# One 512-column product for context and its rest, with the two halves added on VectorE

### Which function is being tuned?

```python
# x: (4, 256, 256) f32, ctx: (4, 1601, 256) f32
h = layernorm(x)
scores = einsum('bsd,bmd->bsm', h, ctx) / 16          # 256 x 1601 for each batch
attn = softmax(where(mask, scores, -1e30))
readout = einsum('bsm,bmd->bsd', attn, ctx)           # the weighed sum
x = x + tanh(g_xattn) * where(any(mask), readout, 0)
h = layernorm(x)
y = fp8dot(gelu(fp8dot(h, w_gating[0])) * fp8dot(h, w_gating[1]), w_linear)
return x + tanh(g_ffn) * y
```

### What was edited?

The two products with `pT_hi` of each context piece become one of 512 columns: high by high lands in columns 0 to 255 of `pv`, high by rest in columns 256 to 511. The products with `pT_lo` stay. VectorE adds the two halves of `pv` to `xs` in two instructions, the second waiting for the first.

```diff
             def add_attention(j):
                 dve.wait_ge(fo_ready, dve_o[("O", j)])
                 dve.wait_ge(weighed, pe_weigh[("V", j, weighing(j)[-1])])
+                link(nc.vector.scalar_tensor_tensor(out=xs[:, j, :], in0=pv[:, D:2 * D], scalar=fo[:, j:j + 1],
+                                                    in1=xs[:, j, :], op0=ALU.mult, op1=ALU.add))
                 nc.vector.scalar_tensor_tensor(out=xs[:, j, :], in0=pv[:, 0:D], scalar=fo[:, j:j + 1],
                                                in1=xs[:, j, :], op0=ALU.mult, op1=ALU.add).then_inc(pv_used, 1)
...
                 for t in range(t0, t1):
-                    for part in range(2):
-                        nc.tensor.matmul(pv[:, 0:D], pT_hi[0:parts, t, :], ctx[0:parts, t - t0, D * part:D * (part + 1)],
-                                         start=(g == first and t == t0 and part == 0), stop=False)
+                    nc.tensor.matmul(pv[:, :], pT_hi[0:parts, t, :], ctx[0:parts, t - t0, :],
+                                     start=(g == first and t == t0), stop=False)
```

### Where does the old version spend its time?

The page is one execution under the profiler, slowest core; times in us unless marked ns, Lnnn a source line. Parts: engine busy times, 40 slices in busy tenths (PEclk is TensorE's granted clock), DMA queues, the critical chain, the costliest instruction groups (busy, mean ns, idle before and its releaser), DMA issues.

```text
span 122.4 us, 2482 instructions
## 1 busy us (share of the span) xinstructions
PE 117.3 (96%) x824; PEld 101.2 (83%) x824; DVE 91.9 (75%) x210; ACT 90.6 (74%) x138; POOL 94.3 (77%) x71
## 2 busy tenths in 40 slices
PE   6979999999999999999999999999999999999990
PEld 4766889889899999999998999989988894454880
DVE  2277999767889697949999984975578967677751
ACT  4599988899379888966988986957894759756100
POOL 3089369699999999999999999999999976910000
PEclk9999999999999999999999999999999999999999
DMA  3999999999999999999154064320050000001054
GB/s 96 330 312 193 180 240 143 255 239 206 221 238 230 236 208 296 198 311 157 34 185 162 0 202 141 101 78 0 0 161 11 8 0 0 0 0 43 0 168 140
DMA packets 28969, 17.51 MB, mean 143 GB/s; under 512 B 19608, under 2 KB 28060, under 8 KB 28956
## 3 DMA queue, kind: packets, MB, share of 16 engines
q1 hardware_dynamic: 28952, 17.34, 61.5%
q10 hardware_dynamic: 4, 0.00, 0.0%
HBM read 16.29 MB, written 1.05 MB: 142 GB/s over the span
## 4 chain that ended last, share of the span: by engine, by line
PE 88%; DMA 5%; ACT 2%; SPq 1%; DVE 1%; issue 0%
PE pv L769 20%; PE ring L734 12%; PE pv L773 10%; PE scores L747 10%; PE scores L751 10%; PE scores L752 10%; PE scores L793 9%; PE ring L809 6%; DMA cn<-in_ctx_dram 5%; PE pv L793 1%; PE ring L793 1%; ACT chl_a L494 1%; PE ring L732 1%; DVE cTl_a L601 1%; ACT gate L542 0%; ACT x2T L528 0%
## 5 line engine op out<-in xcount | busy, mean ns | idle before, releaser
L479 ACT ACTIVATE pT_hi<-ring 128x512 fp32r<-128x512 f32 (+1 forms) x32 | 15.5, 513 | 11.6 <-PE ring L734 11.5
L601 DVE TENSOR_TENSOR pT_lo<-ring,pT_hi 128x512 fp32r<-128x512 f32 (+1 forms) x32 | 18.1, 580 | 5.2 <-ACT pT_hi L479 5.1
L421 POOL TENSOR_TENSOR chl_a<-cn,chl_a 128x1024 fp32r<-128x1024 f32 x8 | 19.2, 2404 | 1.1 <-ACT chl_a L494 1.1
L618 DVE CUSTOM_DVE_ANT_0 sp<-scores,bias 128x1024 f32<-128x1024 f32 (+1 forms) x16 | 15.6, 981 | 5.3 <-PE scores L752 4.6
L421 POOL TENSOR_TENSOR chl_b<-cn,chl_b 65x256 fp32r<-65x256 f32 (+1 forms) x8 | 13.3, 1661 | 7.3 <-ACT chl_b L494 7.2
L769 PE MATMUL pv<-chl_a,pT_hi 128*128 128x256 f32 x128 | 18.4, 286 | 0.0
L769 PEld LDWEIGHTS pv<-chl_a,pT_hi 128*128 128x128 f32 x128 | 16.4, 189 | 0.6 <-issue 0.3
L734 PE MATMUL ring<-ident,sp 128*128 128x128 f32 (+1 forms) x104 | 14.8, 272 | 0.0
L514 ACT ACTIVATE sp<-sp,nb,sc 128x1601 f32<-128x1601 f32 x8 | 13.8, 1726 | 1.3 <-DVE nb L626 1.1
L436 POOL TENSOR_TENSOR wq<-ws,wg 128x1024 bf16<-128x1024 f32 x6 | 14.3, 2390 | 0.5
L429 POOL TENSOR_TENSOR cTl_a<-cr,cTh_a 128x1024 fp32r<-128x1024 f32 x6 | 14.4, 2401 | 0.1
(11 more groups left out here) (81 smaller groups left out, 267.3 us busy)
## 6 DMA issues: line engine op xcount, KB each, us to landing
cn<-in_ctx_dram SPq DMA_DIRECT2D x12, 512.0 KB, 6.1
cb<-in_ctx_dram SPq DMA_DIRECT2D x36, 128.0 KB, 5.5
ws<-in_L_ffn_w_gating_dram SPq DMA_DIRECT2D x4, 512.0 KB, 6.5
ws<-in_L_ffn_w_linear_dram SPq DMA_DIRECT2D x2, 512.0 KB, 3.8
out_dram<-xs SPq DMA_DIRECT2D x8, 128.0 KB, 1.9
mrow<-in_mask_BxS_bk_dram SPq DMA_DIRECT2D x4, 200.1 KB, 5.9
xs<-in_x_dram SPq DMA_DIRECT2D x1, 512.0 KB, 5.3
cn<-in_ctx_dram SPq DMA_DIRECT2D x4, 65.0 KB
```

The costliest lines, as they stand in the source:

```text
L421: nc.gpsimd.tensor_tensor(chl(b, g)[0:parts, :, D:2 * D], cn[0:parts, t0:t1, :], chl(b, g)[0:parts, :, 0:D].bitcast(f32), ALU.subtract).th ...
L479: nc.scalar.activation(dst, bank_view(f, size), ACT.Copy, scale=-FOLD if f[0] == "X" else 1.0).then_inc(hi_ready, 1)
L601: nc.vector.tensor_tensor(dst, bank_view(f, size), hi.bitcast(f32), ALU.subtract).then_inc(freed, 1)
L618: nc.vector.tensor_tensor_reduce(out=sp[:, j % 2, cols], in0=banks[:, at_col:at_col + cols.stop - cols.start], in1=bias[:, b % 2, cols], s ...
```

### How long did it take before?

| what | value |
|---|---|
| time, median of 3 runs (range) | 124.03 us (123.87 to 124.36) |
| profiled execution: its time, its span | 124.17 us, 122.4 us |
| TensorE (PE) busy | 117.3 us, 96% of the span |
| TensorE weight loads (PEld) busy, beside the products | 101.2 us, 83% |
| VectorE (DVE) busy | 91.9 us, 75% |
| ScalarE (ACT) busy | 90.6 us, 74% |
| GpSimd (POOL) busy | 94.3 us, 77% |
| share of PE in the chain that ended last | 88% |
| of it: L769 (`pT_hi` products), L773 (`pT_lo` products) | 20%, 10% |
| granted TensorE clock | 0.998 of full |

### What did the forecast say?

TensorE was taken to bound the kernel where the change acts. Two unhidden add delays less the product saving, 0.5 + 0.5 - 0.25 = 0.75 us, gave 124.03 + 0.7 = 124.7 us, range 124.1 to 125.3 us.

### Did it help?

Slower: a run takes 0.64% more time than it did.

The change made the kernel slower by 0.64%: ratio 1.0064, 95% interval 1.0039 to 1.0090. Its median is 125.00 us (124.77 to 125.44, 6 runs), against 124.31 us (123.87 to 124.47, 6 runs) for the kernel before on the same chip. All runs of the changed kernel lie inside the forecast range except the slowest; the forecast was 124.7 us.

The account below looks back on a forecast made before the run.

Parts of the forecast that it names:

- TensorE bounds it, so that every hole comes through: Where the change acts, the chain of waits is almost unbroken TensorE products, so whatever TensorE saves or waits reaches the end.
- Saving of the product, 0.25 us (0.1 to 0.3): 104 fewer TensorE products with the same columns, 1 to 3 ns saved each; weight loads were already hidden.
- Tile 5's add delays the weighed sum of tile 6 by 0.5 us: Add ends at 86.72 us, sum starts at 86.91 with only short transposes ahead; it should start some 0.5 us later.
- The other six adds, tile 3's among them, are hidden: Each delays `pv` and `xs` some 0.53 us, hidden because TensorE has one or more microseconds of other work between tiles.
- Tile 7's add moves the end of its chain by 0.5 us, over the last normalisation and two gates of ScalarE without a gap: A 0.53 us delay moves normalisation, gates and the copy awaited by TensorE's second feed-forward half, some 0.5 us.

### Why was the prediction right in sign and size, and which steps of it missed?

The main cause is the second VectorE add, wherever VectorE's own queue or TensorE right behind it has less than half a microsecond to spare. With the wide product and no second add the kernel was faster than before (123.77 us, ratio 0.9967); with the old products and a second add alone it was slower (ratio 1.0126); with both, 1.0064. So over the product alone the second add costs 1.0064 - 0.9967 = 0.97%, 1.2 us (each of the two is known to about 0.25%), and the product gives back 0.33%, 0.4 us. With the second add kept only in tiles 2, 3, 5 and 7 the ratio was 1.0074; only in tiles 0, 1, 4 and 6, 0.9983.

Where the 1.2 us went is read by setting the chain of waits of the changed kernel beside that of the product alone, in stretches between the same instructions: +0.69 us up to the last transposes of tile 5, +0.50 us up to the end of the first products of the weighed sum of tile 6, -0.14 us given back before the first eight feed-forward products near 94 us, +0.25 us up to the second half of the feed-forward products, +0.04 us to the last add: 1.34 us in all in these two executions.

- **TensorE bounds it, so that every hole comes through.** Right: the 0.69 and 0.50 us reached the last add, less 0.14 us.
- **Saving of the product, 0.25 us (0.1 to 0.3).** Right in kind: the columns stay, and four wide products take 0.93 us where eight narrow ones took 0.94. From 35 us to the last add the product alone is 0.12 us shorter than before (84.13 for 84.25 us); by the medians' ratio it saves 0.16 to 0.66 us. Both agree with the term at its edges. The Trainium skill, "TensorE: Matmul & The Clock Gate", section "Wait — 56ns, not 53.3ns?", gives each product about 2.5 ns beyond its columns once the clock is up; the two traces' 1 to 3 ns per product removed agree with it.
- **Tile 5's add delays the weighed sum of tile 6 by 0.5 us.** Right: the sum began at 86.91 us, 0.19 us after the add had ended, and begins at 87.89 in the changed kernel, 0.05 us after the second add. Of the 0.50 us over the product alone, 0.40 lie ahead of the sum and 0.10 in its first products (1.19 for 1.08 us).
- **The other six adds, tile 3's among them, are hidden.** This step failed. It asked only whether TensorE has other work before it needs `pv` again, and not what stands behind the add in VectorE's own queue. Tile 3's add stands ahead of the copy that frees the ring bank for the transposes of tile 5. That copy had nothing to spare: before, it ended at 69.80 us and the weight loads of the transposes began at 69.85. In the changed kernel it ended 0.64 us later and the transposes started at 70.50 us instead of 69.92. With the second add in tile 3 alone the same hole appeared, 0.52 us in that stretch, and the ratio rose from 0.9967 to 1.0006 (each known to about 0.2%). VectorE came to tile 3's adds already 0.13 us late (65.77 for 65.64 us). Most of that comes from the adds of tiles 0 and 1 and not from tile 2's: counted from the transposes near 52.1 us, VectorE reached tile 3's add after 13.52 us with the product alone, 13.70 in the changed kernel, 13.71 with second adds in tiles 0, 1, 4 and 6, and 13.61 with them in tiles 2, 3, 5 and 7. Tile 1's add is not hidden either. It made VectorE late for a scaling of weights that GpSimd waits for; from 50 us on GpSimd's queue ran 0.2 us later, and at 67.7 us TensorE needs the piece of the context's rest that GpSimd makes. With second adds in tiles 0, 1, 4 and 6 the trace has 0.19 us of loss, all of it ahead of the last transposes of tile 5.
- **Tile 7's add moves the end of its chain by 0.5 us, over the last normalisation and two gates of ScalarE without a gap.** The term was mis-sized, and this is not the only way. With the second add in tile 7 alone the second half of the feed-forward products started 0.25 us later. On the way named, the two gates stand in the trace as one piece of 1.25 us, but the second, at 104.12 us, had waited for products of TensorE that ended at 104.10. Pushed together the gates take 1.06 us, so the piece held a gap of 0.19 us; and the normalisation ahead of them had been ready 0.1 us before it was taken up. 0.52 - 0.1 - 0.19 = 0.23 us are left. The other way is TensorE's own: the third pair of the feed-forward products is written to the banks `ring` and `pv`, and waits for the same add. With the second add in tile 7 alone they waited for it until 101.55 us and started 0.23 us later than without it (101.32), and the eight products ahead of the second gate ended at 104.33 us instead of 104.09, 0.24 us later. The two ways end within about 0.03 us of each other, so either alone would have given nearly all of the 0.25 us, and no run separates them.

So 124.7 us came out near 125.0 in part by luck. Errors stood against each other: the 0.69 us up to the transposes of tile 5 were missing, while 0.25 us of tile 7's term and the 0.14 us given back were too much. The stretch from 52.1 us to the last add grew by 1.29 us (67.25 to 68.54), while the two whole executions differ by 0.89 us and the medians by 0.64% of 124.3, 0.8 us (0.5 to 1.1), against the 0.7 us forecast. Of the gap between 1.29 and 0.89 us, 0.44 us lie at the end: from the start of the last add to the end of the span the kernel before took 3.03 us and the changed one 2.59; the six other traces took 2.6 to 2.7. The record has one trace of the kernel before, so whether it always ends that late is open.

### What carries over to other kernels?

Halving the number of products without reducing columns gives nanoseconds; an instruction added on another engine gives half a microsecond, wherever that engine's queue has less to spare than its length. Ask of an added instruction not only who waits for its result, but what stands behind it in its own queue, and how long before its use each of these was done. An instruction that ends just in time hides no wait in the trace and still has nothing to spare: compare its end with the start of what it frees. A piece of "x2" in a timeline can hold a gap: compare it with other pairs, and see in the chain of waits what released the second.

### What did the runs show that was not expected?

A VectorE instruction that waits for the one ahead costs more than its row says. The add of 0.47 us at 65.64 us of the kernel before let the next instruction start 0.39 us after it (66.03 us), while in the changed kernel the waiting second add started 0.50 us after the first (65.77 to 66.27 us). So two linked adds held VectorE for 0.90 us (65.77 to 66.67) where one had held it for 0.39: the added 0.48 us instruction took 0.51 us of the queue.

A delay of half a microsecond can change which of two engines goes first. With the product alone VectorE's scaling of `wg` (128x1024 f32) began at 47.48 us, ahead of a GpSimd instruction at 47.58, and took 0.69 us, while GpSimd's took 2.65. In the changed kernel it came at 47.90 us, behind GpSimd's at 47.45, and took 2.30 us, while GpSimd's took 2.20. No run here shows why.
